# Low halves of the expert weights: from four GpSimd passes to two VectorE operations

## The edit

POOL's scaling and subtracting passes go. DVE gets, in sub-step 2 of each of the first 16 steps, two operations that multiply the staged value by 64 and subtract the high half in one pass. They stand behind DVE's own negate and moments of that sub-step and ahead of shift2, which gives ACT the shift of the second layer norm.

```
--- before.py
+++ after.py
@@ pool, step @@
-                if G[0]:
...
-                    pool.wait_ge(whi_done, 2 * b + 2)
-                    pool.nop(nofuse=True)
-                    pool.tensor_scalar(wst1[:, :], wst1[:, :], SW, 1.0, ALU.mult, ALU.mult).then_inc(wsc_done, 1)
-                    pool.tensor_scalar(wst2[:, :, :], wst2[:, :, :], SW, 1.0, ALU.mult, ALU.mult).then_inc(wsc_done, 1)
                 if next_graph(G) and not G[4] and G[1]:
                     rstd1(*next_graph(G))
-                if G[0]:
...
-                    pool.wait_ge(wsc_done, 2 * b + 2)
-                    pool.nop(nofuse=True)
-                    pool.tensor_tensor(w1l[:, b, :], wst1[:, :], w1h[:, b, :], ALU.subtract).then_inc(wlo_done, 1)
-                    pool.tensor_tensor(w2l[:, bass.ds(b * KC, KC), :], wst2[:, :, :], w2h[:, bass.ds(b * KC, KC), :], ALU.subtract).then_inc(wlo_done, 1)
@@ vector, step @@
+                    if t == 2 and G[0]:
+                        weights_low(2 * G[0][0] + G[0][1])
                     if t == 1 and G[4]:
                         one_hots(G[4])
                         chosen(G[4])
                     if t == 2 and G[3]:
                         shift2(*G[3])
...
+            def weights_low(b):
+                ve.wait_ge(whi_done, 2 * b + 2)
+                ve.nop(nofuse=True)
+                ve.scalar_tensor_tensor(w1l[:, b, :], wst1[:, :], SW, w1h[:, b, :], ALU.mult, ALU.subtract).then_inc(wlo_done, 1)
+                ve.scalar_tensor_tensor(w2l[:, bass.ds(b * KC, KC), :], wst2[:, :, :], SW, w2h[:, bass.ds(b * KC, KC), :], ALU.mult, ALU.subtract).then_inc(wlo_done, 1)
```

More of the change, by code:

```diff
@@ L272, in build_gat_moe @@
         whi_done = sem("whi_done")
-        wsc_done = sem("wsc_done")
         wlo_done = sem("wlo_done")
@@ L497, in step @@
                     pool.tensor_tensor(rs2[:, :], ve2[:, :], halfs[:, :], ALU.pow).then_inc(rs2_done, 1)
-                if G[0]:
-                    q, s = G[0]
-                    b = 2 * q + s
-                    pool.wait_ge(whi_done, 2 * b + 2)
-                    pool.nop(nofuse=True)
-                    pool.tensor_scalar(wst1[:, :], wst1[:, :], SW, 1.0, ALU.mult, ALU.mult).then_inc(wsc_done, 1)
-                    pool.tensor_scalar(wst2[:, :, :], wst2[:, :, :], SW, 1.0, ALU.mult, ALU.mult).then_inc(wsc_done, 1)
                 if next_graph(G) and not G[4] and G[1]:
                     rstd1(*next_graph(G))
-                if G[0]:
-                    q, s = G[0]
-                    b = 2 * q + s
-                    pool.wait_ge(wsc_done, 2 * b + 2)
-                    pool.nop(nofuse=True)
-                    pool.tensor_tensor(w1l[:, b, :], wst1[:, :], w1h[:, b, :], ALU.subtract).then_inc(wlo_done, 1)
-                    pool.tensor_tensor(w2l[:, bass.ds(b * KC, KC), :], wst2[:, :, :], w2h[:, bass.ds(b * KC, KC), :], ALU.subtract).then_inc(wlo_done, 1)
                 if next_graph(G) and G[4]:
```

## The computation

```
x = x + elu(softmax(leaky_relu(s1 + s2) * adj) @ h + beta * h)   # h = layernorm(x) @ W
l = layernorm(x) @ Wg + bg ; top 2 of 8 experts, softmax of the two
x = x + sum over the 2 experts of  weight * ((silu(a) * g) @ W2[e] + b2[e])
      # a, g = split(layernorm(x) @ W1[e] + b1[e]);  W1: 8 x 256 x 1024, W2: 8 x 512 x 256
```

## The kernel as it stood

| | |
|---|---|
| median of 3 runs | 1097.72 us (1097.66 to 1098.55) |
| profiled execution | 1098.29 us, span 1096.5 us |
| busy, PE / DVE / ACT / POOL | 935.8 / 724.9 / 503.7 / 523.2 us |
| granted TensorE clock, 120 to 330 us / 430 us to the end | 0.89 / 0.99 |
| first part, second part | to about 400 us / to the end |

### Its profile

One profiled execution on the slowest core, in us unless ns is written; L12 is line 12 of the kernel. 1 busy time (PEld: TensorE's weight loads), 2 busy tenths in 40 slices (PEclk: granted clock), 3 DMA queues, 4 the chain that ended last, 5 costly groups with the idle time before them and its releaser, 6 DMA issues. The chain is left out here.

```text
span 1096.5 us, 28682 instructions
## 1 busy us (share of the span) xinstructions
PE 935.8 (85%) x7082; PEld 796.5 (73%) x7083; DVE 724.9 (66%) x2310; ACT 503.7 (46%) x1092; POOL 523.2 (48%) x437
## 2 busy tenths in 40 slices
PE   4877998899888629999999999989999999998993
PEld 3766777777777517877777777777777778777773
DVE  3768898888888535666566666666666666666663
ACT  2665677677767413433333333333333333333331
POOL 5365888888886751333333333333333333333333
PEclk9898899898989759999999999999999999999997
DMA  5424335434532341333333333333333333333332
GB/s 186 152 95 153 138 129 190 178 130 136 205 140 78 141 170 30 60 57 54 56 54 58 58 51 55 58 58 57 54 57 54 57 58 57 49 58 58 58 54 34
DMA packets 53902, 98.01 MB, mean 89 GB/s; under 512 B 7984, under 2 KB 30832, under 8 KB 53744
## 3 DMA queue, kind: packets, MB, share of 16 engines
q0 software_dynamic: 26592, 35.67, 19.1%
q1 hardware_dynamic: 26864, 61.74, 17.8%
q10 hardware_dynamic: 416, 0.26, 0.1%
HBM read 50.94 MB, written 46.70 MB: 89 GB/s over the span
## 5 line engine op out<-in xcount | busy, mean ns | idle before, releaser
L541 POOL DMA_INDIRECT out_dram<-ys,tok x142 | 224.6, 1582 | 465.7 <-DVE ys L1225 421.8
L722 PE MATMUL bank<-xsT,w1h 128*128 128x256 f16 x2272 | 342.5, 274 | 3.3 <-DVE xsT L1176 3.3
L892 ACT ACTIVATE sil<-bank,b1T 128x256 f32<-128x256 f32 x284 | 132.6, 467 | 245.9 <-PE bank L722 244.1
L722 PEld LDWEIGHTS bank<-xsT,w1h 128*128 x2272 | 222.9, 98 | 30.4 <-issue 3.9
L722 PE MATMUL bank<-xsT,w1l 128*128 128x256 f16 x1136 | 217.6, 273 | 0.0
L906 ACT ACTIVATE ah<-act 128x256 f16<-128x256 f32 x284 | 117.4, 415 | 166.5 <-DVE act L1185 166.5
L1185 DVE SCALAR_TENSOR_TENSOR act<-bank,b1S,sil 128x256 f32<-128x256 f32 x284 | 131.2, 481 | 87.6 <-issue 42.0
L735 PE MATMUL bank<-w2h,ah 128*128 x568 | 155.3, 273 | 25.8 <-issue 14.7
L636 PE MATMUL bank<-hs,pT 128*128 128x257 f32 x512 | 146.6, 437 | 35.1 <-DVE zb L1044 33.9
L527 POOL DMA_INDIRECT expert_rows<-xn,slot x128 | 138.7, 1083 | 44.8 <-issue 38.9
L735 PE MATMUL bank<-w2h,al 128*128 x568 | 154.7, 272 | 0.0
(11 more groups left out here) (129 smaller groups left out, 1351.4 us busy)
## 6 DMA issues: line engine op xcount, KB each, us to landing
xs<-expert_rows SPq DMA_DIRECT2D x71, 260.0 KB, 2.6
xt<-in_x_dram SPq DMA_DIRECT2D x16, 512.0 KB, 5.7
wst<-in_L_ffn_W_dram SPq DMA_DIRECT2D x16, 512.0 KB
xr<-in_x_dram SPq DMA_DIRECT2D x16, 512.0 KB, 3.4
out_dram<-xr SPq DMA_DIRECT2D x16, 512.0 KB, 4.7
wst<-in_L_ffn_W_dram SPq DMA_DIRECT2D x16, 256.0 KB
expert_rows<-pad SPq DMA_DIRECT2D x9, 260.0 KB, 2.8
out_dram<-ys,tok POOLq DMA_INDIRECT x142, 3.8
```

Of the source, the lines that this page charges most:

```text
L541: pool.indirect_dma_start(out=acc_d, out_offset=bass.IndirectOffsetOnAxis(ap=tok[s][:, j:j + 1], axis=0), in_=ys[s][:, j, :], in_offset=No ...
L722: i_ = pe.matmul(o, w[:, e * KC + k, f:f + P], xsT[s][:, h * KC + k, :], start=(n_ == 0), stop=(n_ == 3 * KC - 1))
L892: act_(sil[m % 2][:, :], bank[2 + m][:, 0:T], ACT.Silu, bias=b1T[:, bass.ds(e * MT + m, 1)], scale=1.0 / (SX * SW)).then_inc(sil_done, 1)
```

## A guess before measuring

With no engine free by much, the order inside a step was taken to decide. DVE's 2.3 us back less 1.98 added nets 0.3 a step, mostly slack; 2 to 3 us of gain were booked: 1095 us, range 1086 to 1103.

## On the chip

The edit cost 0.6% of the run time.

The changed kernel took 1103.26 us (median of 10 executions, 1100.69 to 1109.37) against 1097.72 us before: ratio 1.006, interval 1.0039 to 1.0081. It is slower by about 5.5 us, and it spreads over 9 us where the kernel before spread over 2 (over 5 us in 25 executions of a later series). The profiled execution was the fastest of the ten, 1100.69 us with a span of 1098.9 us.

The account below looks back on a forecast made before the run.

Parts of the forecast that it names:

- the strongest way to the other side: New DVE operations ahead of the division freeing the attention's bank delay PE's attend and what follows: 1104 us; slower, chance 0.28.
- POOL's passes stall DVE, and that time comes back: DVE's leaky operation and sum over 8 columns, if stalled behind POOL, give back about 1.55 and 0.8 us, 2.3 a step.
- The new operations cost 1.98 us a step, so the net is 0.3 us less DVE time: On DVE, 128x1024 adds 1.28 us and 128x512 0.70; net 0.3 less a step, some 5 over 16 graphs if DVE-paced.
- Most of what comes back is slack, and a gain of 2 to 3 us remains: DVE waits 1.89 us for ACT at 211.29; the booked 2 to 3 us come mostly from steps where DVE is late.
- The normalising on ScalarE: ACT's normalising at 204.79 us was said to have room for the shift that DVE now gives it 2 us later.
- The steady step read from the timeline stands for all: One step of about 21 us, near 199 to 211 us, was read as a loop ACT, DVE, PE with POOL beside.
- The attend starts 0.8 us later a step, and half of that over 15 steps gives 1104 us: PE's attend at 204.22 starts 0.8 us later each step; projection, ACT's copies and the next step follow: 1104 us.

## Afterwards

### Why the prediction was wrong

The prediction was 1095 us in a range of 1086 to 1103, with a chance of 0.47 for faster; the kernel took 1103.26 us, slower by 0.6% (ratio 1.006, interval 1.0039 to 1.0081). The side on which it came out had been named as the strongest way to the other side, at 1104 us, with a chance of 0.28 for slower; that price lay above the prediction's own range.

**The main cause is the place of the two VectorE operations, above all in the first four steps.** There ScalarE writes the high halves only in its sub-step 2. VectorE, which takes its instructions in order, waited for them (7.8 us in four waits in one trace), then spent 1.9 us on the low halves, and only then divided the attention's sums, which TensorE needs to reuse the PSUM bank. With the operations moved behind all other work of sub-step 3 in the first four steps alone, the kernel took 1096.37 us (ratio to before 0.9985, interval 0.9966 to 1.0005): the loss is gone. Moved in the other twelve steps alone it took 1103.54 us (1.0041, interval 1.0020 to 1.0062). Moved in all it took 1086.99 us (0.9907, interval 0.9888 to 0.9926), 14 us below the change as made in the same series (1101.27), with the same operations on the same engines.

The third and fourth step together (from ScalarE's third copy of a piece of W1 to its fifth) took 41.3 us before, 44.6 and 50.9 in two traces of the changed kernel, and 37.2 with the operations late in all steps.

The shares do not add up. Moving the first four steps is worth 0.7%, or 1.3% once the others are moved. Moving the other twelve is worth 0.8% once the first four are moved, and by itself 0.2%, within the intervals, although the traces show it shorten the step by 0.31 to 0.34 us in both cases. In the traces the rest stands in the drain and in the part behind it, which vary by 4 and 5 us from trace to trace for a reason that no run here isolates.

Step by step:

- *POOL's passes stall DVE, and that time comes back.* Right. The leaky operation went from a mean of 1080 to 685 ns, the sum over 8 columns from 782 to 157 ns. The Trainium skill (SBUF — State Buffer, section "SBUF: two separate sides") says that VectorE and GpSimd share a port pair, which an operation of VectorE with two SBUF inputs and one of GpSimd that reads SBUF cannot hold together: the one that comes first keeps it until it ends; these rows agree: the bf16 sum had taken 0.99 us, up to the end of POOL's second subtraction.
- *The new operations cost 1.98 us a step, so the net is 0.3 us less DVE time.* The size was right, 1.22 + 0.68 = 1.90 us. A part of the stalls moved: a subtraction over 4 columns went from a mean of 144 to 800 ns, since POOL's product with beta now often meets it, 16 x 0.66 = 10 us. DVE's busy time in all fell by 1.9 us (724.9 to 723.0), where 5 had been counted.
- *Most of what comes back is slack, and a gain of 2 to 3 us remains.* This step failed. It compared sums of DVE time and left out where in the sub-step the time falls. The slack of 1.9 us lay at the end of the step, at the wait for ScalarE; the new operations stood in sub-step 2, ahead of the division. In steady steps TensorE's idle time spent waiting for the division rose from 18.7 to 26.8 us between 120 and 330 us. With the operations cut to one column (and the low halves left out of the result) the step was 21.53 us, with the full operations late 21.51, with the full operations in their place 21.85: 1.9 us of work cost 0.34 us a step ahead of the division, and nothing that shows behind it. The normalising on ScalarE had the room that was claimed for it: it had no wait in the step near 200 us, and 1.30 us in the fourth step.
- *The steady step read from the trace stands for all.* This failed too, and cost the most. One step near 200 us was read, where ScalarE writes the high halves in sub-step 1 and VectorE finds them ready. The code gives another place in the first four steps, and there GpSimd had done the waiting before, up to 10.9 us at a time. Handing work to a busier engine hands over its waits as well.
- *The attend starts 0.8 us later a step, and half of that over 15 steps gives 1104 us.* Right in kind, and near in sum by luck. In the steady steps TensorE waited 1.28 us in the step that was read, yet the step grew by only 0.24 us over before: TensorE idled 0.65 us a step longer and was busy 0.41 us less, at a granted clock of 0.92 against 0.89. Over 15 steps that makes 3.6 us, not 6; the rest came from the first steps and from the part behind them. In the third step of one trace it waited 3.02 us, and the next eight products ran at the lower level of the clock, 1.2 GHz: 3.77 us against 1.90. The Trainium skill (TensorE: Matmul & The Clock Gate, section "Part 1: The HAM clock gate") says that an idle array falls to half its clock, and this row agrees. Others show that the length of the wait alone does not decide: with the operations late in all steps the products behind a wait of 3.54 us took 1.97 us.

The spread comes in part from that. Two traces of the same changed kernel differ by 9 us when ScalarE copies the sixth piece of W1 (109.39 and 118.43 us), at granted clocks of 0.92 and 0.82 from 30 to 120 us, and by nothing in the steady step (21.85 and 21.87). In the fourth step both waited 3.10 us, and the eight products behind took 1.97 us in the one and 3.76 in the other. Against the kernel before, the trace of the fastest execution even gained 3.3 us up to that copy, lost 2.4 in ten steps, 0.5 in the drain (from the last such copy to the first load of sorted rows) and 2.8 in the tile part behind it; the other trace lost 5.7, 2.6, 0.5 and 1.2. So the first steps of the fastest execution lost nothing against the kernel before; they lost what the change could have gained there.

Two things stay open. The tile part, which the change does not touch, took 691.4 to 696.4 us in eight traces, and the drain 75.4 to 79.4. GpSimd's last store in its loop is not the reason: it took 1.80 us in place of 1.67 in all kernels but the one before, also where the tile part took 691.6 us. And with only the first four steps late, the executions still spread from 1090.9 to 1100.6 us, so the wait in those steps is not the spread's only source.

### What to carry to other kernels

Before moving work onto an in-order engine, list what stands right behind the new place and who waits for that: 1.9 us of work a step cost 14 us more ahead of a division that freed a PSUM bank than at the end of the step (1101.27 against 1086.99 us). Check where the inputs become ready in the first steps of a software pipeline as well as in the steady ones. Relieving the shared engine was worth 10 us here (1086.99 against 1096.59 us in the same series), once the work stood where the engine had slack. Of that, 7.8 us lie before the sixth step's copy; in the third step they are stalls of VectorE beside GpSimd (1.36 us) and the attend at half clock behind them (1.56 us), and the other steps were not taken apart.

### What the runs showed of the hardware

- A stall behind GpSimd can move rather than go when the work shifts in time: beside the same 1.1 us product with beta a 128x4 subtraction of VectorE took 1.54 us (0.15 without company) in seven steps after the change and in none before, while its leaky operation, 1.05 to 1.71 us beside the product in six steps before (0.69 without company), met it no more from the fifth step on.
- One idle stretch of 3 us can cost two or three times its length: the third step took 27.0 us in place of the 18.3 with the operations late, 3.0 of it the wait itself, 1.9 and 1.8 two attends at half clock. In the fastest execution it took 24.6.
- The length of one wait does not tell whether the clock falls. In the first 120 us, eight products took 2.87 to 3.77 us behind each wait of 1.95 to 1.98 us, in all eight traces, and 1.97 or 1.98 us behind those of 1.07 to 1.50; behind 3.10 and 3.54 us they took either.
- The same program's executions can fall into groups nearly 1% apart on one core (six at 1098.6 to 1102.1 us, four at 1108.2 to 1109.3), where another order of the same operations kept within 2.3 us, in four executions only. In the first ten executions of that program values between the groups occurred too (1103.9, 1106.6 and 1106.9 us).
